# A pre-norm layer on eight cores: the pass over the rows redone, with keys and queries of the second head pair in it

## The chip, the cores and the metric

The kernel runs as one program on 8 cores of one Trainium2 chip. Each core holds one half (2048 rows) of one of the four sequences, and works alone. A time is the device time in microseconds (us) of the slowest core. TensorE (PE), VectorE (DVE), ScalarE (ACT), GpSimd (POOL) and SyncE (SP) run their own instruction streams and meet at semaphores; POOL and SP, and ACT at the start, issue DMAs.

## The reference

One transformer layer over x of shape 4 x 4096 x 1024, 16 heads of 64 columns, then a mixture of experts. Cut to what matters:

```python
n = _layernorm(x)
q, k, v = split(n @ w_qkv.T + b_qkv)              # 16 heads of 64
attn = softmax(q @ k.T / sqrt(1024))              # over 4096 rows
x = x + (attn @ v) @ w_o.T + b_o + n
n = _layernorm(x)
w = softmax of the 2 best of 8 router logits
x = x + sum_e w_e * (n @ W1_e * silu(n @ W3_e)) @ W2_e + shared expert of n
```

## The kernel before

A core needs keys and values for all 4096 rows of its sequence and queries for its own 2048. It works in three parts: a pass over the rows, the attention, and the experts. The heads go in eight pairs of 128 columns.

**The pass** (`proj_load`, `proj_pool`, `proj_pe`, `proj_act`, `proj_dve`, up to 164.4 us). The 4096 rows are 32 blocks of 128. SP loads a block into one of eight tiles `XT` (4 KB in each of 128 partitions), and waits for the normalisation of block k - 8 before it loads block k (L244, L245). DVE takes mean and variance of each block (L463 to L466), and then for four blocks at once the reciprocal root (`roots`, L473 to L479), which frees ACT. ACT normalises a block into `XLNB`, of which there are two (L415). PE transposes the block in eight matmuls (L324), and DVE (even blocks) and ACT (odd blocks) copy the result to `XH`, the transposed rows, which stay in SBUF.

PE's order is written out by hand, in stages s = 0 to 7. A stage transposes blocks 4s to 4s + 3, and from stage 1 on it then makes the products of the four blocks before (r = s - 1): keys of head pair 0 (`head_pair`, 8 matmuls of 512 columns, L332), values of pairs 0 and 1 in two groups (`values`, 16 matmuls of 256 columns each, L342), and for the first four r also queries of pair 0. Stage 7 makes r = 6 and r = 7. ACT's order is the same: in a stage it normalises and copies, always one block ahead, and then evacuates the products (L429, L434). So ACT has to pass `norm(4s + 4)` before it evacuates a product of stage s. `head_pair` has two PSUM banks: from the third product on PE waits until ACT has evacuated the one two before. Ahead of the first product PE waits for the weights `WKQ` and `WVP` of pair 0:

```python
        if s == 1:
            TE.wait_ge(S["wkq"][0], 32)
            TE.wait_ge(S["wvp"][0], 16)
```

POOL issues the weight loads, with a cast to bf16 on the way, in the order: keys and queries of pair 0, values of pairs 0 and 1, keys and queries of pair 1, values of pairs 2 and 3 (L252, L259; 2 x 256 KB, 512 KB, 2 x 256 KB, 512 KB as they land). All of them are on the same POOL queue. The rows of `WKQ` are 128 columns long, so one load has 1024 short pieces; a load of `WVP` has 1024 of twice that length. After them POOL casts the weights of the shared expert and of the experts to bf16 from DRAM to DRAM, one 1 MB DMA at a time (`cast_shared` 14 times, `cast_expert` 96 times). The first eight of the casts wait for the transposes, `tp` at 3k + 8.

**The guard.** Softmax needs a bound. For each pair, 128 queries out of every 512 are sampled (`sample_queries`, every fourth), multiplied with 8 samples of keys (`samples_pe`, two matmuls, L388), and DVE takes the maximum (`sample_max`, L522). For pair 0 these eight samples come behind the pass, each with its own wait for the maximum before it; after them `guard_pe` and `guard_dve` turn the maxima into `NEGG`, which attention waits for.

**The attention** has 1024 ticks, 128 for each pair (`attn_pe`, `attn_act`, `attn_dve`). In a tick PE makes scores of one tile (L388), ACT takes the exponential of one 128 x 1024 tile (L707), and every second tick PE makes the weighted sums (L662, L668) of two. In between, in every second tick, PE makes quanta of the units of the next pair, by the list of `pair_units`: queries and keys (L569, a quantum is one matmul of 512 columns), values (L583, a quantum is two matmuls of 256), samples and guard. `quota` spreads the quanta evenly over 63 ticks of the pair. In pair 0 that is 193 quanta: 32 for queries, 64 for keys, 64 for values, 33 for samples and guard.

**The experts** and the shared expert follow from 1252 us on. They aren't touched, but for the place in DRAM from which rows are loaded again (`XY`).

## Time and profile before

| | us |
|---|---|
| median of 3 runs | 2668.32 (2659.4 to 2670.86) |
| profiled execution | 2656.99 |
| its span, slowest core (5) | 2655.3 |
| spans of the 8 cores | 2605.9 to 2655.3 |

```profile
## 1 busy us (share of the span) xinstructions
PE 2456.6 (93%) x17393; PEld 1054.1 (40%) x17393; DVE 901.1 (34%) x1506; ACT 1363.3 (51%) x1451; POOL 406.6 (15%) x446
## 2 busy tenths in 40 slices
PE   4679999999999999899899997989889999999998
ACT  4559999999999999999231110011111111111111
PEclk9789999999999999999899999989899999999999
DMA  9966676757676765694640009742942773754272
```

The page gives the busy time of each engine and then the span in 40 equal slices of 66.4 us, each digit the busy share of a slice in tenths. The first two and a half slices are the pass: PE at 4 to 7 tenths, ACT at 4 to 5, the 16 DMA engines at 9. The next 16 are attention, with PE and ACT both at 9. PEclk is the TensorE clock that was granted, in tenths of 2.4 GHz.

### The profile page before, as it was taken

How to read it: one execution, taken by the hardware profiler on the slowest of the kernel's cores; microseconds unless marked ns; L12 is line 12 of the kernel's file. 1: busy time of each engine (PE TensorE's matmuls, PEld its weight loads, DVE VectorE, ACT ScalarE, POOL GpSimd, SP SyncE). 2: the span in 40 equal slices, each digit the busy share in tenths (PEclk: the TensorE clock that was granted, in tenths of full speed). 3: DMA queues.
4: the chain of work that ended last, by engine and by line, in shares of the span. 5: the costliest groups of instructions: out<-in, count | busy, mean ns of one | idle time of the engine just before them, and what ended most of it. 6: DMA issues, size and time to landing. Idle time of an engine off the chain costs nothing.

```text
span 2655.3 us, 47112 instructions; the slowest of 8 cores (2605.9 to 2655.3 us)
## 1 busy us (share of the span) xinstructions
PE 2456.6 (93%) x17393; PEld 1054.1 (40%) x17393; DVE 901.1 (34%) x1506; ACT 1363.3 (51%) x1451; POOL 406.6 (15%) x446
## 2 busy tenths in 40 slices
PE   4679999999999999899899997989889999999998
PEld 3423333333333332222564443434344444444443
DVE  6523434343434343444753221212112222222221
ACT  4559999999999999999231110011111111111111
POOL 1000000000000000000000001023223333333331
PEclk9789999999999999999899999989899999999999
DMA  9966676757676765694640009742942773754272
GB/s 227 167 112 105 112 112 112 111 106 112 112 112 113 112 112 104 124 199 115 205 149 5 1 8 297 228 126 35 313 124 36 226 226 66 196 181 82 37 219 32
DMA packets 95835, 343.14 MB, mean 129 GB/s; under 512 B 50416, under 2 KB 54928, under 8 KB 83376
## 3 DMA queue, kind: packets, MB, share of 16 engines
q0 software_dynamic: 71008, 265.67, 49.3%
q1 hardware_dynamic: 18368, 65.74, 7.9%
q10 hardware_dynamic: 6240, 8.72, 1.4%
q8 instruction: 148, 2.42, 0.4%
q14 instruction: 71, 0.58, 0.1%
HBM read 803.74 MB, written 161.48 MB: 364 GB/s over the span
## 4 chain that ended last, share of the span: by engine, by line
PE 63%; issue 12%; DMA 11%; ACT 10%; DVE 2%; DVEq 1%; ACTq 0%; SPq 0%; POOL 0%; POOLq 0%
PE PS L388 10%; ACT PT L707 9%; PE PS L1479 9%; PE PS L1494 9%; PE PS L1504 8%; PE PS L662 8%; PE PS L569 6%; DMA XBG<-x2s,TOKW 6%; PE PS L583 3%; PE PS L668 3%; DMA out<-YB 2%; DMA YB<-yscr 2%; PE PS L628 2%; PE PS L1019 1%; DMA XT<-x_kv 1%
## 5 line engine op out<-in xcount | busy, mean ns | idle before, releaser
L707 ACT ACTIVATE PT<-PS,NEGG 128x1024 bf16<-128x1024 f32 x1024 | 1077.5, 1135 | 31.2 <-PE PS L388 28.7
L1551 ACT ACTIVATE SILH<-PS 128x512 bf16<-128x512 f32 x156 | 93.2, 597 | 862.5 <-PE PS L1494 697.1
L388 PE MATMUL PS<-QP,KP 64*128 64x512 bf16 x2048 | 400.8, 387 | 33.5 <-ACT PT L707 32.0
L662 PE MATMUL PS<-PT,VA 128*32 128x512 bf16 x4096 | 315.9, 385 | 0.9 <-ACT PT L707 0.9
L1494 PE MATMUL PS<-W13S,XBT 128*128 128x512 bf16 x1248 | 303.5, 387 | 0.0
L1504 PE MATMUL PS<-W13S,XBT 128*128 128x512 bf16 x1248 | 298.3, 382 | 0.0
L1479 PE MATMUL PS<-W2S,HTB 128*128 128x512 bf16 x1248 | 282.1, 379 | 0.0
L388 PEld LDWEIGHTS PS<-QP,KP 64*128 64x128 bf16 x2048 | 103.0, 92 | 424.6 <-issue 423.9
L1580 DVE TENSOR_TENSOR SILH<-PS,SILH 128x512 bf16<-128x512 f32 x156 | 107.9, 692 | 452.0 <-PE PS L1504 345.7
L978 PE MATMUL PS<-XL2T,SW 128*128 128x512 bf16 x1024 | 222.8, 379 | 2.8 <-DVE HT L1113 2.8
L1367 POOL DMA_INDIRECT W13S<-w13b,IDX x156 | 156.4, 1002 | 407.5 <-PE PS L978 153.7
L668 PE MATMUL PS<-PT,onesb 128*32 128x512 bf16 x2048 | 200.0, 380 | 0.0
L569 PE MATMUL PS<-XH,WKQ 128*128 128x512 bf16 x672 | 192.0, 385 | 0.0
L1494 PEld LDWEIGHTS PS<-W13S,XBT 128*128 128x128 bf16 x1248 | 122.9, 100 | 143.8 <-issue 9.6
L1479 PEld LDWEIGHTS PS<-W2S,HTB 128*128 128x128 bf16 x1248 | 120.4, 98 | 138.2 <-issue 0.4
L1504 PEld LDWEIGHTS PS<-W13S,XBT 128*128 128x128 bf16 x1248 | 118.1, 99 | 121.5 <-issue 3.4
L1570 DVE COPY HTB<-PS 128x512 bf16<-128x512 bf16 x156 | 66.3, 425 | 263.0 <-PE PS L1473 231.1
L978 PEld LDWEIGHTS PS<-XL2T,SW 128*128 128x128 bf16 x1024 | 100.0, 98 | 122.4 <-issue 4.2
L1053 ACT ACTIVATE TH<-PS 128x512 bf16<-128x512 f32 x64 | 38.2, 597 | 185.3 <-PE PS L978 185.3
L1019 PE MATMUL PS<-SW,HT 128*128 128x512 bf16 x512 | 115.8, 389 | 14.8 <-DVE YB L1154 14.2
L284 POOL DMA_DIRECT2D w13b<-w13f x64 | 31.8, 496 | 596.9 <-DMA w13b<-w13f 596.9
L1374 POOL DMA_INDIRECT W2S<-w2b,IDX x78 | 77.1, 988 | 291.6 <-PE PS L1479 220.5
(160 smaller groups left out, 2024.4 us busy)
## 6 DMA issues: line engine op xcount, KB each, us to landing
w13b<-w13f POOLq DMA_DIRECT2D x64, 1024.0 KB, 9.2
w2b<-w2f POOLq DMA_DIRECT2D x32, 1024.0 KB, 9.2
XT<-x_kv SPq DMA_DIRECT2D x32, 512.0 KB, 14.1
wsb<-wsf POOLq DMA_DIRECT2D x14, 1024.0 KB, 9.4
SW<-wsb SPq DMA_DIRECT2D x14, 1024.0 KB, 41.3
XY<-x_kv SPq DMA_DIRECT2D x16, 512.0 KB, 13.2
yscr<-XY SPq DMA_DIRECT2D x16, 512.0 KB, 4.0
x2s<-XL SPq DMA_DIRECT2D x16, 512.0 KB, 2.9
```

The lines of the kernel that those rows point to most:

```text
L388: mm = TE.matmul(PS[:, b + a, :], K[64 * a:64 * a + 64, k:k + 128], Q[64 * a:64 * a + 64, q:q + 512], start=True, stop=True, tile_position ...
L569: mm = TE.matmul(unit_bank(E, u), E["WKQ"][:, n % 2, 1 if kind == "q" else 0, dc, :], E["XH"][:, dc, 512 * i:512 * i + 512], start=(dc == ...
L662: mm = TE.matmul(PS[32 * c:32 * c + 32, 4, :], V[:, j + d, o:o + 32], E["PT"][:, (g + d) % NPT, 512 * (c // 2):512 * (c // 2) + 512], star ...
L668: mm = TE.matmul(PS[32 * c:32 * c + 32, 5, :], E["onesb"][:, 0:32], E["PT"][:, (g + d) % NPT, 512 * a:512 * a + 512], start=(j == 0), stop ...
L707: AC.activation(E["PT"][:, g % NPT, :], PS[:, 2 * (g % 2):2 * (g % 2) + 2, :].rearrange("p a q -> p (a q)"), AF.Exp, bias=E["NEGG"][:, P:P ...
L978: mm = TE.matmul(PS[:, (2 * i + k) % 4, :], W[:, dc, k, o:o + 128], E[f"XL2T{t}"][:, dc, :], start=(dc == 0), stop=(dc == 7))
L1019: mm = TE.matmul(PS[:, second_bank(q), :], E[f"HT{t}"][:, hc, 128 * j:128 * j + 128], SW[:, r, o:o + 512], start=(hc == 0), stop=(hc == 15))
L1367: GP.indirect_dma_start(out=E[f"W13S{s}{c}"].rearrange("p a k h -> p (a k h)"), out_offset=None, in_=w13[c], in_offset=off(ap=E["IDX"][:, ...
L1479: mm = TE.matmul(PS[:, 4 + h, :], E["HTB"][:, hc, :], E[f"W2S{n % 2}{h}"][:, hc, :], start=(hc == 0), stop=(hc == 15))
L1494: mm = TE.matmul(PS[:, g % 2, :], E["XBT"][:, dc, :], E[f"W13S{s}{c}"][:, dc, 0, :], start=(dc == 0), stop=(dc == 7))
L1504: mm = TE.matmul(PS[:, 2 + g % 2, :], E["XBT"][:, dc, :], E[f"W13S{s}{c}"][:, dc, 1, :], start=(dc == 0), stop=(dc == 7))
L1580: VE.tensor_tensor(out=E["SILH"][:, g % 2, :], in0=PS[:, 2 + g % 2, :], in1=E["SILH"][:, g % 2, :], op=ALU.mult).then_inc(S["hm"], 1)
```

## The change

- **Two pairs in the pass.** `proj_pe` makes keys of pairs 0 and 1 for all rows, and queries of both for r < 4 (`pass_units`): four `head_pair` products for r = 0 to 3 and two for r = 4 to 7, ahead of both `values`; 24 in all instead of 12. `pair_units(0)` loses its four q and eight k units and keeps 97 of 193 quanta. The four `sample_queries` of pair 1 stand at the start of `attn_dve`.
- **The first wait.** At s = 1 PE waits for `wkq` of both pairs and for `WVP`.
- **Wider loads.** `x_kv` is laid out so that four blocks lie beside one another in a row. A load brings two blocks, 8 KB in each partition, in 16 loads instead of 32. Eight tiles `XT` now hold 16 blocks; load m waits for the normalisation of block 2m - 15.
- **Groups of blocks.** DVE takes the roots over groups of 2, 2, 4, 8, 8, 4 and 4 blocks instead of eight times 4; the copies of the group before stand among the statistics.
- **Samples among products.** The samples of pair 0 stand between the products of r = 5, 6 and 7.
- **Casts behind the rows.** POOL waits for load 13 of 16 and then casts without the waits for transposes.

```diff
@@ -27,12 +27,15 @@
 CF_REV, CF_IOTA, CF_PID, CF_RB = 0, 8, 48, 49
 NCONST = 11
 NPT = 5
+STATS = (2, 2, 4, 8, 8, 4, 4)
 
 
 def pair_units(p):
 
     q = [("q", s, 8) for s in range(4)]
     sg = [("s", i, 3 if i < 7 else 6) for i in range(8)] + [("g", 0, 3), ("g", 1, 3)]
+    if p == 0:
+        return [("v", i, 8) for i in range(8)] + sg
     if p < 6:
         return q + [x for i in range(8) for x in (("k", i, 8), ("v", i, 8))] + sg
     if p == 6:
@@ -86,7 +89,7 @@
 
 
 def declare(nc, E):
-    for nm, sh in (("x_kv", [4096, D]), ("wqT", [D, D]), ("wkT", [D, D]), ("wvT", [D, D]),
+    for nm, sh in (("x_kv", [1024, 4 * D]), ("wqT", [D, D]), ("wkT", [D, D]), ("wvT", [D, D]),
                    ("bq", [128, NP]), ("bk", [128, NP]), ("bv", [128, NP]), ("bor", [32, D]),
                    ("w13f", [16384, 2048]), ("w2f", [8192, 2048]), ("wsf", [3584, 2048]),
                    ("cf", [128, 128]), ("wr32", [128, 8, 8]), ("lt8", [128, 8, 8]),
@@ -113,8 +116,8 @@
     sb("TOKW", [128, NB, 2], I32, 256)
     sb("IDX", [128, NB], I32, 576)
     sb("ST", [128, 12], F32, 768)
-    sb("NVP", [128, 4], F32, 832)
-    sb("NAP", [128, 4], F32, 864)
+    sb("NVP", [128, 8], F32, 832)
+    sb("NAP", [128, 8], F32, 864)
     sb("NEGG", [128, 32], F32, 1024)
     sb("identf", [128, 128], F32, 1152)
     sb("slt", [128, 128], BF16, 1664)
@@ -157,7 +160,7 @@
     sb("LR", [128, 2, 512], BF16, kf + 161792)
     sb("HDS", [128, NP, 2048], BF16, kf + 163840)
     for i in range(8):
-        sb(f"XT{i}", [128, 1024], F32, kf + 163840 + 4096 * i)
+        sb(f"XT{i}", [128, 2, 1024], F32, kf + (163840, 112640)[i // 4] + 8192 * (i % 4))
 
     sb("BOR", [32, D], F32, kf + 98304)
     sb("EB", [32, D], F32, kf + 102400)
@@ -236,13 +239,22 @@
 
 
 
+def x_rows(E, k, n=1):
+
+    return E["d_x_kv"][128 * (k // 4):128 * (k // 4) + 128, D * (k % 4):D * (k % 4 + n)]
+
+
+def x_tile(E, k):
+    return E[f"XT{k // 2 % 8}"][:, k % 2, :]
+
+
 def proj_load(nc, E, S):
     SY = nc.sync
-    x3 = E["d_x_kv"].rearrange("(r p) d -> r p d", p=128)
-    for k in range(32):
-        if k >= 8:
-            SY.wait_ge(S["xn"], k - 7)
-        SY.dma_start(out=E[f"XT{k % 8}"][:], in_=x3[k]).then_inc(S["xin"][k % 8], 16)
+    for m in range(16):
+        if m >= 8:
+            SY.wait_ge(S["xn"], 2 * m - 14)
+        SY.dma_start(out=E[f"XT{m % 8}"].rearrange("p a d -> p (a d)"),
+                     in_=x_rows(E, 2 * m, 2)).then_inc(S["xin"][m % 8], 16)
     SY.dma_start(out=E["x2s"][2048:2176], in_=E["d_zpad"][:]).then_inc(S["pad"], 16)
 
 
@@ -290,16 +302,15 @@
     load_v(GP, E, S, 0)
     load_kq(GP, E, S, 1)
     load_v(GP, E, S, 1)
+    GP.wait_ge(S["xin"][5], 32)
     for k in range(NCAST_S):
-        if k < 8:
-            GP.wait_ge(S["tp"], 3 * k + 8)
         cast_shared(GP, E, S, k)
     GP.wait_ge(S["castS"], 16 * NCAST_S)
     for k in range(NCAST_E):
         n, i = divmod(k, 13)
         if i == 0 and n + 2 < 8:
             if n == 0:
-                GP.wait_ge(S["k0e"], 12)
+                GP.wait_ge(S["k0e"], 24)
             else:
                 GP.wait_ge(S["free"], UNO[n][0])
             load_kq(GP, E, S, n + 2)
@@ -325,11 +336,11 @@
                               E["XLNB"][:, k % 2, 128 * dc:128 * dc + 128], E["identb"][:])
         mm.then_inc(S["tp"], 1)
 
-    def head_pair(n, i, s):
+    def head_pair(n, p, i, s):
         if n >= 2:
             TE.wait_ge(S["k0e"], n - 1)
         for dc in range(8):
-            mm = TE.matmul(PS[:, 2 + n % 2, :], E["WKQ"][:, 0, i, dc, :],
+            mm = TE.matmul(PS[:, 2 + n % 2, :], E["WKQ"][:, p, i, dc, :],
                            E["XH"][:, dc, 512 * s:512 * s + 512], start=(dc == 0), stop=(dc == 7))
         mm.then_inc(S["k0"], 1)
 
@@ -344,6 +355,11 @@
                                start=(dc == 0), stop=(dc == 7))
         mm.then_inc(S["v0"], 1)
 
+    def sample(i):
+        TE.wait_ge(S["s0e"], 4 + i)
+        TE.wait_ge(S["k0e"], sum(len(pass_units(r)) for r in range(i)) + 1)
+        samples_pe(nc, E, 0, i).then_inc(S["s0"], 1)
+
     TE.wait_ge(S["idb"], 16)
     n = 0
     for s in range(8):
@@ -352,27 +368,34 @@
         if s == 0:
             continue
         if s == 1:
-            TE.wait_ge(S["wkq"][0], 32)
+            for p in range(2):
+                TE.wait_ge(S["wkq"][p], 32)
             TE.wait_ge(S["wvp"][0], 16)
         for r in (s - 1, s) if s == 7 else (s - 1,):
             TE.wait_ge(S["ted"], 2 * r + 2)
             TE.wait_ge(S["tea"], 2 * r + 2)
-            head_pair(n, 0, r)
-            n += 1
+            for p, i in pass_units(r):
+                head_pair(n, p, i, r)
+                n += 1
+            if r >= 6:
+                sample(3 * r - 16)
             values(2 * r)
-            if r < 4:
-                head_pair(n, 1, r)
-                n += 1
+            if r >= 5:
+                sample((0, 3, 6)[r - 5])
             values(2 * r + 1)
-    TE.wait_ge(S["k0e"], 12)
-    for i in range(8):
-        TE.wait_ge(S["s0e"], 4 + i)
-        samples_pe(nc, E, 0, i).then_inc(S["s0"], 1)
+            if r >= 5:
+                sample((1, 4, 7)[r - 5])
+    TE.wait_ge(S["k0e"], n)
     TE.wait_ge(S["const"], 16 * NCONST)
     TE.wait_ge(S["ng"], 1)
     guard_pe(nc, E, 0, 6).then_inc(S["gt"], 1)
     TE.wait_ge(S["ng"], 2)
     guard_pe(nc, E, 1, 7).then_inc(S["gt"], 1)
+
+
+def pass_units(r):
+
+    return [(p, i) for p in range(2) for i in range(2 if r < 4 else 1)]
 
 
 def samples_pe(nc, E, n, i):
@@ -409,10 +432,10 @@
     def norm(k):
         if k >= 32:
             return
-        AC.wait_ge(S["st"], k // 4 + 1)
+        AC.wait_ge(S["st"], next(i for i in range(len(STATS)) if k < sum(STATS[:i + 1])) + 1)
         if k >= 2:
             AC.wait_ge(S["tp"], k - 1)
-        AC.activation(E["XLNB"][:, k % 2, :], E[f"XT{k % 8}"][:], AF.Identity,
+        AC.activation(E["XLNB"][:, k % 2, :], x_tile(E, k), AF.Identity,
                       bias=E["NM"][:, k:k + 1], scale=E["RS"][:, k:k + 1]).then_inc(S["xn"], 1)
 
     def columns(k):
@@ -421,13 +444,13 @@
                       PS[:, k % 2, :].bitcast(BF16).rearrange("p (c q) -> p c q", c=8),
                       AF.Copy).then_inc(S["tea"], 1)
 
-    def head_pair(n, i, s):
+    def head_pair(n, p, i, s):
         AC.wait_ge(S["k0"], n + 1)
         if n == 0:
             AC.wait_ge(S["const"], 16 * NCONST)
-        dst = E["KP0"] if i == 0 else E["QP0"]
+        dst = E[f"KP{p}"] if i == 0 else E[f"QP{p}"]
         AC.activation(dst[:, 512 * s:512 * s + 512], PS[:, 2 + n % 2, :], AF.Identity,
-                      bias=E["bk" if i == 0 else "bq"][:, 0:1], scale=1.0).then_inc(S["k0e"], 1)
+                      bias=E["bk" if i == 0 else "bq"][:, p:p + 1], scale=1.0).then_inc(S["k0e"], 1)
 
     def values(n):
         AC.wait_ge(S["v0"], n + 1)
@@ -444,12 +467,10 @@
         if s == 0:
             continue
         for r in (s - 1, s) if s == 7 else (s - 1,):
-            head_pair(n, 0, r)
-            n += 1
+            for p, i in pass_units(r):
+                head_pair(n, p, i, r)
+                n += 1
             values(2 * r)
-            if r < 4:
-                head_pair(n, 1, r)
-                n += 1
             values(2 * r + 1)
 
 
@@ -458,23 +479,22 @@
     PS = E["PS"]
 
     def stats(k):
-        xt = E[f"XT{k % 8}"]
-        VE.wait_ge(S["xin"][k % 8], 16 * (k // 8 + 1))
-        VE.bn_stats(E["ST"][:, 0:6], xt[:, 0:512])
-        VE.bn_stats(E["ST"][:, 6:12], xt[:, 512:1024])
+        VE.wait_ge(S["xin"][k // 2 % 8], 16 * (k // 16 + 1))
+        VE.bn_stats(E["ST"][:, 0:6], x_tile(E, k)[:, 0:512])
+        VE.bn_stats(E["ST"][:, 6:12], x_tile(E, k)[:, 512:1024])
         VE.drain()
         VE.bn_aggr(E["MVR"][:, k % 8, :], E["ST"][:])
         VE.drain()
 
-    def roots(k):
+    def roots(k, n):
 
         i = k % 8
-        RS = E["RS"][:, k:k + 4]
-        VE.tensor_scalar(E["NVP"][:], E["MVR"][:, i:i + 4, 1], EPS, None, ALU.add)
-        VE.drain()
-        rstd_columns(VE, E["NVP"][:], RS, E["NAP"][:])
-        VE.drain()
-        VE.scalar_tensor_tensor(out=E["NM"][:, k:k + 4], in0=E["MVR"][:, i:i + 4, 0], scalar=-1.0,
+        RS = E["RS"][:, k:k + n]
+        VE.tensor_scalar(E["NVP"][:, 0:n], E["MVR"][:, i:i + n, 1], EPS, None, ALU.add)
+        VE.drain()
+        rstd_columns(VE, E["NVP"][:, 0:n], RS, E["NAP"][:, 0:n])
+        VE.drain()
+        VE.scalar_tensor_tensor(out=E["NM"][:, k:k + n], in0=E["MVR"][:, i:i + n, 0], scalar=-1.0,
                                 in1=RS, op0=ALU.mult, op1=ALU.mult)
         VE.drain().then_inc(S["st"], 1)
 
@@ -485,21 +505,26 @@
                        ).then_inc(S["ted"], 1)
 
     VE.memset(E["CMP"][:], 0.0)
-    for k in range(4):
-        stats(k)
-    roots(0)
-    for s in range(8):
-        for k in range(4 * s + 4, 4 * s + 8):
-            if k < 32:
-                stats(k)
-            if k % 2 == 0:
-                columns(k - 4)
-        if s < 7:
-            roots(4 * s + 4)
-    for s in range(4):
-        VE.wait_ge(S["k0e"], 2 * s + 2)
-        sample_queries(nc, E, 0, s).then_inc(S["s0e"], 1)
-    for i in range(8):
+    k = 0
+    for g, size in enumerate(STATS):
+        before = STATS[g - 1] if g else 0
+        for i in range(size):
+            stats(k + i)
+            if g == len(STATS) - 1 and i in (1, 3):
+                for s in (i - 1, i):
+                    VE.wait_ge(S["k0e"], 4 * s + 4)
+                    sample_queries(nc, E, 0, s).then_inc(S["s0e"], 1)
+            for c in range(k - before + i * before // size, k - before + (i + 1) * before // size):
+                if c % 2 == 0:
+                    columns(c)
+        roots(k, size)
+        k += size
+    for i in range(2):
+        VE.wait_ge(S["s0"], i + 1)
+        sample_max(nc, E, i).then_inc(S["s0e"], 1)
+    for c in range(32 - STATS[-1], 32, 2):
+        columns(c)
+    for i in range(2, 8):
         VE.wait_ge(S["s0"], i + 1)
         sample_max(nc, E, i).then_inc(S["s0e"], 1)
     guard_dve(nc, E, 0, 0, None)
@@ -722,7 +746,7 @@
     SY.wait_ge(S["qk"], 896)
     SY.dma_start(out=E["BOR"][:], in_=E["d_bor"][:]).then_inc(S["bor"], 16)
     for j in range(4):
-        SY.dma_start(out=E["XY"][:, j, :], in_=r3[j]).then_inc(S["xy"][j], 16)
+        SY.dma_start(out=E["XY"][:, j, :], in_=x_rows(E, j)).then_inc(S["xy"][j], 16)
     for k in range(2, 10):
         SY.dma_start(out=E["SW"][:, k, :], in_=ws[k]).then_inc(S["swl"][k], 16)
     post_sync(nc, E, S)
@@ -828,6 +852,8 @@
         VE.drain().then_inc(S["ee"], 1)
 
     VE.memset(E["LR"][:], 0.0)
+    for s in range(4):
+        sample_queries(nc, E, 1, s)
     for g in range(1024):
         p, tick = divmod(g, 128)
         P, j = divmod(g, 32)
@@ -1664,7 +1689,9 @@
     for c in range(8):
         b, hf = c // 2, c % 2
         m = dict(arrs)
-        m["x_kv"] = np.ascontiguousarray(np.roll(x[b], -2048 * hf, axis=0))
+        m["x_kv"] = np.ascontiguousarray(
+            np.roll(x[b], -2048 * hf, axis=0).reshape(8, 4, 128, 1024).transpose(0, 2, 1, 3)
+            .reshape(1024, 4096))
         in_maps.append(m)
     res = run_bass_kernel_spmd(nc, in_maps, core_ids=list(range(8)))
     out = np.empty((4, 4096, 1024), dtype=np.float32)
...
```

What is left out follows the same layout: `attn_sync` and `post_sync` read a block of rows through `x_rows`.

## Rows read from the trace of the kernel before

**Rows 1.** Windows: us, busy us of each engine (x instructions), PEclk, DMA share, GB/s.

```profile
0.00:164.40 164.40, 91.38 (x629) 59.72 (x631) 85.47 (x227) 69.46 (x77) 10.76 (x20) 0.83 0.91 178
171.20:282.20 111.00, 110.87 (x1045) 38.68 (x1037) 38.85 (x50) 109.92 (x102) 7.25 (x13) 1.00 0.67 110
```

**Rows 2.** Windows of the exponentials (L707) alone, in pair 7.

```profile
1125.00:1225.00 100.00, 100.00 (x100) 1.00 0.94 201
```

**Rows 3.** Waits, start to 170 us: engine, line, waited for; us, times, longest.

```profile
PE PS L324 <- ACT XLNB L415: 56.5, 23, 19.8
DVE ST L463 <- DMA XT<-x_kv: 28.9, 11, 5.4
```

**Rows 4.** Timeline of PE in the pass: start, us, engine, line, operation.

```profile
38.04 3.43 PE L332 MATMUL PS<-XH,WKQ 128*128 128x512 bf16 x8
...
46.53 0.61 PE L324 MATMUL PS<-identb,XLNB 128*128 128x128 bf16 x8
...
52.74 2.92 PE L332 MATMUL PS<-XH,WKQ 128*128 128x512 bf16 x8
...
112.48 3.62 PE L332 MATMUL PS<-XH,WKQ 128*128 128x512 bf16 x8
...
132.49 3.62 PE L332 MATMUL PS<-XH,WKQ 128*128 128x512 bf16 x8
...
145.12 0.39 PE L388 MATMUL PS<-QSAMP,KP 64*128 64x512 bf16 x2
```

**Rows 5.** The chain that ended last, in the pass: start, us, what.

```profile
41.47 1.75 PE PS L342 x16
43.22 1.73 PE PS L332 x8
```

**Rows 6.** Timeline of all engines at the last sample and the guard.

```profile
159.43 0.61 PE L388 MATMUL PS<-QSAMP,KP 64*128 64x512 bf16 x2 [1.48 <-DVE CM L522]
160.14 1.23 DVE L522 TENSOR_REDUCE CM<-PS 128x8 f32<-128x1024 f32 x1 [0.86 <-PE PS L388]
...
164.37 1.04 PE L388 MATMUL PS<-QP,KP 64*128 64x512 bf16 x4 [0.41 <-DVE NEGG L542]
```

**Rows 7.** Timeline of all engines: the roots of blocks 4 to 7, and ACT behind them.

```profile
27.22 0.17 DVE L473 TENSOR_SCALAR NVP<-MVR 128x4 f32<-128x4 f32 x1
...
30.19 1.24 ACT L415 ACTIVATE XLNB<-XT,NM,RS 128x1024 bf16<-128x1024 f32 x1 [5.96 <-DVEq L479]
```

**Rows 8.** Tile WKQ, start to 170 us: its first four loads.

```profile
DMA to landing us min/median/max: 20.1/27.0/42.8
```

**Rows 9.** Timeline of POOL: the last of those loads issued, and the first cast.

```profile
5.36 0.94 POOL L252 DMA_DIRECT2D WKQ<-wqT  x1
...
38.80 0.55 POOL L268 DMA_DIRECT2D wsb<-wsf  x1 [31.63 <-PE PS L324]
```

**Rows 10.** DMA queues, 8 to 14 us: packets, MB, share of 16 engines' time.

```profile
q1 hardware_dynamic: 387, 1.41, 76.7%
q0 software_dynamic: 398, 0.10, 18.2%
```

**Rows 11.** DMA queues, 26 to 32 us.

```profile
q1 hardware_dynamic: 389, 1.41, 73.9%
q0 software_dynamic: 405, 0.17, 24.1%
```

**Rows 12.** DMA queues, 20 to 26 us.

```profile
q0 software_dynamic: 1838, 0.64, 94.8%
```

**Rows 13.** DMA issues, whole span: tensors, engine, count, KB each, us to landing.

```profile
wsb<-wsf POOLq DMA_DIRECT2D x14, 1024.0 KB, 9.4
```

**Rows 14.** Timeline of POOL: the end of the casts for the shared expert, and of all casts.

```profile
211.20 0.91 POOL L252 DMA_DIRECT2D WKQ<-wkT  x1 [9.53 <-DMA wsb<-wsf]
...
1192.40 0.49 POOL L284 DMA_DIRECT2D w2b<-w2f  x1 [16.33 <-DMA w2b<-w2f]
1437.18 1.01 POOL L1381 DMA_INDIRECT XBG<-x2s,TOKW  x1 [244.29 <-issue]
```

More of the change, by code:

```diff
@@ L714, in attn_sync @@
     SY = nc.sync
-    r3 = E["d_x_kv"].rearrange("(r p) d -> r p d", p=128)
     ws = E["wsb"].rearrange("(s p k) d -> s p (k d)", p=128, k=2)
@@ L897, in post_sync @@
     SY = nc.sync
-    r3 = E["d_x_kv"].rearrange("(r p) d -> r p d", p=128)
     y3 = E["yscr"].rearrange("(r p) d -> r p d", p=128)
@@ L905, in post_sync @@
     for s in range(4, 8):
-        SY.dma_start(out=E["XY"][:, s, :], in_=r3[s]).then_inc(S["xy"][s], 16)
+        SY.dma_start(out=E["XY"][:, s, :], in_=x_rows(E, s)).then_inc(S["xy"][s], 16)
     for k in range(16):
@@ L913, in post_sync @@
             SY.wait_ge(S["yst"][k - 2], 16)
-            SY.dma_start(out=E["XY"][:, k - 2, :], in_=r3[k + 6]).then_inc(S["xy"][k - 2], 16)
+            SY.dma_start(out=E["XY"][:, k - 2, :], in_=x_rows(E, k + 6)).then_inc(S["xy"][k - 2], 16)
     SY.wait_ge(S["to"], 24)
```

## The prediction, on record before the changed kernel ran

> **What bounds the kernel now.** I read the cores first (the slowest is core 5, span 2655.3 us), then its span in windows of each engine. The reader is to see two regimes in [rows 1]. In the pass, 0 to 164.4 us, no engine is full: PE is busy 91.4 us, DVE 85.5, ACT 69.5, and the DMA engines have a share of 0.91. In attention PE and ACT are both full: from 171.2 to 282.2 us PE is busy 110.9 of 111.0 us and ACT 109.9, for 102 exponentials, 1.088 us a tick. Which of the two sets that pace is read from pair 7, which has fewer quanta: there 100 exponentials take 100.0 us [rows 2]. So ACT's floor is 1.00 us a tick, and in pair 0 PE is late by 0.09 us a tick.
>
> The waits say what the pass hangs on [rows 3]: PE waits 56.5 us for the normalisation, in 23 pieces, and DVE 28.9 us for rows to land. The timeline of PE [rows 4] shows how a stage is built: products of r = 0 from 38.0 to 46.5 us, then transposes, and the products of r = 1 from 52.7. The gap of 6.2 us between two sets of products is PE and ACT going hand in hand over four blocks, and it doesn't depend on how many products there are. There are six such gaps that matter here (before r = 1 to 6); r = 7 follows r = 6 directly.
>
> **The change, part by part.** I place everything by W, the moment at which PE begins the products of r = 0; before it is 38.0.
>
> *Products.* The first product behind a gap takes about 3.4 us for 8 matmuls [rows 4], 1.2 GHz, and later ones 1.73, 2.4 GHz; a group of values 1.75 [rows 5]. Changed: r = 0 to 3 have four head products and two groups of values, 3.4 + 3 x 1.73 + 2 x 1.75 = 12.1 us each, 48.4. r = 4 to 6 have 3.4 + 1.73 + 3.5 = 8.6 each, 25.9. r = 7 has no gap ahead of it: 7.0. With six gaps, 37.2, this is 118.5 us.
>
> *Samples.* Before, they stand behind the last product: 145.12 us [rows 4] to the end of the last reduction at 161.4 [rows 6], 16.3 us, each with its own wait. Now seven stand among products. From one sample to the next is 2.1 us (0.61 of matmuls and 1.48 of waiting [rows 6]), hardly more than the product that stands between them, so I charge only the matmuls; the first is recorded with 0.39 us [rows 4] and overlaps its neighbour, I take 0.33 each, 2.3 in all. Bounds: 0 and 3 us more, if the waits stick out by 0.4 each. The last sample with its reduction is 1.75 us. The guard behind it stays: 161.4 to 164.37, 3.0 us.
>
> *Groups of roots.* ACT takes `norm(4s + 4)` ahead of the evacuations, and this now needs a group of up to 8. For blocks 8 to 15 DVE is done while PE still waits for weights (below). For blocks 16 to 23, DVE has block 14's copy, one block's statistics (1.7 us), the roots (27.22 to 30.19, 3.0 us [rows 7]) and ACT a normalisation and a copy behind the transposes. That is some 7 us into r = 2, where PE has filled its two banks after 5.1: 2 us lost. In r >= 4 there are only two head products, both banks are free, nothing is lost. One more call of `roots` near the start puts DVE 3 us later, so the floor of W is 41. This is bounded by 0 and by 3 x 4 us if each of three groups held PE.
>
> Together attention's first scores come at W + 118.5 + 2.3 + 2 + 1.75 + 3.0 = W + 127.6; before they come at 164.4.
>
> *W.* PE now needs keys' and queries' weights of pair 1 too. Before, the last of these four loads landed 42.8 us after issue [rows 8], issued at 5.36 [rows 9]: 48.2 us, though nobody waited for it. That alone makes W 48.2. And the weights become later, because the row loads no longer leave gaps. In [rows 10] and [rows 11] both queues are backlogged: 387 row packets and 398 weight packets in 6 us, then 389 and 405. One for one, though a row packet carries 3.7 KB and a weight packet 0.25 KB. In [rows 12] SP was waiting for tiles: weights went 1838 packets in 6 us, 306 a us. Before, that regime came from 20 us on, since only 4 MB of rows fitted into the tiles. Now 8.4 MB fit, and loads 8 to 11 go as soon as blocks 1, 3, 5 and 7 are normalised, all before PE waits; then 12 loads, 12.6 MB, have no gap. At 1.41 to 1.58 MB in 6 us they end at 50 to 56 us; were wide pieces a fifth quicker than the mean of these two, at 44. I take 50. They are 12 x 128 = 1536 packets, if one piece of 8 KB is one packet, and 1536 weight packets go with them. Needed are 2 x 1024 for pair 0, 1024 for values, 2 x 1024 for pair 1: 5120. The remaining 3584 at 306 a us are 11.7 us. So W = 62. If 8 KB became two packets, 3072 would go along, and W = 57. Ends of W: 48 (nothing slower) to 68 (rows to 56 us).
>
> The Trainium skill, DMA: Bandwidth & Descriptors, section Queues, rings and completion order, says that an engine takes turns between queues by packets of typically 9 to 17 descriptors. With turns of that size the short weight pieces would go nine or more for each row piece, and W would be the floor of 41. The counts of [rows 10, 11] are against this. By the one the sum is 2664, by the other 2684.
>
> *Casts.* The first cast moves from 38.8 us [rows 9] to about 90 (load 13 needs block 11's normalisation at W + 19). The 14 casts ended at 211 before [rows 14]; now they end near 90 + 14 x 9.4 [rows 13] = 222. Pair 2's weights come right behind and are needed one pair into attention, near 320. The last expert cast is issued at 1192 and the next POOL work is at 1437 [rows 14]: a shift of 10 to 20 us is covered; without that cover it would be paid in full. What the casts give back is real: from r = 5 to r = 6 it took 20.0 us before [rows 4], where a gap and its products make 6.2 + 3.4 + 3.5 = 13.1, as rows came late beside casts. My sum from W has none of these 7 us.
>
> *Pair 0 of attention.* It has 97 quanta instead of 193, so PE's share of a tick falls below ACT's floor. 102 ticks go from 111.0 to 102.0 us: -9.0 (bounds 0 and -12, all 128 ticks with the cold start). Sample copies on DVE (four of 0.2 us) lie beside ticks in which DVE has little.
>
> *Sum.* 62 + 127.6 - 164.4 = +25.2; less 9.0: +16.2 us. On the profiled execution's own 2656.99 that is 2673.2. The median shown is 2668.32, 11.3 above it; I add the difference to the median: 2684.5.
>
> **The rivals.** Every one uses the same sum with another W or another gap.
>
> 1. *The weights are no later than before, or hardly.* W = 41 to 48: 41 + 127.6 - 164.4 - 9.0 = -4.8 and +2.4, thus 2664 to 2671. For it: how a DMA engine shares its time between 8 KB pieces and short ones no row shows. The Trainium skill's rule above, in DMA: Bandwidth & Descriptors, section Queues, rings and completion order, is this rival's end at the floor. Against: the one-for-one counts. I give 0.10 to W at the floor and 0.25 to values from there to 59.
>
> 2. *PE keeps its clock, and the pass becomes shorter: faster.* Four products in a row instead of two might leave PE at 2.4 GHz through the gap. Then seven first products take 1.73 instead of 3.4, 11.7 us less. With W = 41 the sum is -16.5, 2652. It decides on the other side from W = 44 downward. With W = 62 it only makes +4.5. Against: the clock falls in the gap, in which PE makes only four short sets of transposes, and the gap stays as long.
>
> 3. *The groups hold PE more.* If ACT holds each of r = 1 to 3 for 3 to 4 us, 10 us come on top: 2694.
>
> 4. *The gain in pair 0 is not there*, as when DVE or the queue of exponentials keeps 1.088: 2693.
>
> **How the numbers follow.** About 0.5% of 2668, 13.3 us, is what a measurement of this kernel can tell from no change. Slower by more than that needs W over 59, other terms as above; this is the forecast (0.42) together with rivals 3 and 4 (0.05 each): 0.52. Rival 1, and values of W between 48 and 59 (as with 4 KB packets), give no difference: 0.35. Rival 2 with an early W, or a DMA that gains so much from wide pieces that the gaps shrink too: 0.13. The range: W at 68 with one of rivals 3 and 4 in part gives 2697; at the lower end W at 41 with a part of the clock's 11.7 us gives 2660. The likeliest case's own range is 2679 to 2692.
>
> **What would show it.** In the changed profile, PE's first `head_pair` stands at W: 57 to 66 us if I am right, with PE idle from about 41, and the load of pair 1's queries lands just before it. If it stands before 50, the forecast is wrong. The distance from there to the first scores should be 126 to 130 us, and six gaps near 6.2. The exponentials of pair 0 should come at 1.00 us. The queues between 8 and 40 us should show as many weight packets as row packets.

## The result and the profile after

The changed kernel takes 2678.34 us (median of 9 runs, 2668.15 to 2688.06) against 2668.32; the ratio is 1.0063, with a 95% interval of 1.0034 to 1.0092. It is slower by 0.63%, or 16.8 us. (In some executions, whatever the kernel, one die runs at a lower clock: medians may hold such ones, the ratios leave them out and I compare by them, and of e5's profile, which is such a one, I read cores 4 to 7.)

The windows of the slowest core, again core 5 (us, busy us of PE, weight loads, DVE, ACT and POOL, PEclk, DMA share, GB/s), of the changed kernel:

```profile
0.00:187.60 187.60, 110.85 (x725) 66.90 (x726) 82.90 (x215) 78.70 (x89) 10.76 (x20) 0.92 0.77 162
187.60:1265.00 1077.40, 1023.69 (x9710) 337.97 (x9711) 439.76 (x559) 1064.82 (x1018) 62.06 (x114) 1.00 0.68 117
```

The pass ends at 187.6 us where it ended at 164.4 [rows 1]. PE is busy 19.5 us more in it, about the added products. The waits and PE's timeline of the changed kernel, in the pass, say where the rest is:

```profile
PE PS L343 <- DMA WKQ<-wqT: 16.7, 1, 16.7
DVE ST L483 <- DMA XT<-x_kv: 8.0, 1, 8.0
```

```profile
42.17 1.01 PE L335 MATMUL PS<-identb,XLNB 128*128 128x128 bf16 x8 [1.36 <-ACT XLNB L438]
59.89 8.90 PE L343 MATMUL PS<-XH,WKQ 128*128 128x512 bf16 x32 [16.72 <-DMA WKQ<-wqT]
68.63 3.66 PE L353 MATMUL PS<-WVP,XH 128*128 128x256 bf16 x32
72.13 0.61 PE L335 MATMUL PS<-identb,XLNB 128*128 128x128 bf16 x8
...
78.33 8.25 PE L343 MATMUL PS<-XH,WKQ 128*128 128x512 bf16 x32
...
96.12 6.13 PE L343 MATMUL PS<-XH,WKQ 128*128 128x512 bf16 x16
102.78 3.61 PE L343 MATMUL PS<-XH,WKQ 128*128 128x512 bf16 x16 [0.53 <-ACT KP L452]
...
182.96 0.39 PE L411 MATMUL PS<-QSAMP,KP 64*128 64x512 bf16 x2
...
187.59 1.04 PE L411 MATMUL PS<-QP,KP 64*128 64x512 bf16 x4 [0.41 <-DVE NEGG L567]
```

PE has transposed block 7 at 43 us and then stands for 16.7 us until the last load of pair 1's weights has landed (at 38.0 it went straight on before [rows 4]). From then on, up to r = 3, a stage is 32 matmuls of keys and queries, two groups of values, and a gap of 6.2 us with four sets of transposes; from r = 4 on it has 16 matmuls of keys. The DMA queues of the changed kernel, 20 to 26 us (packets, MB, share):

```profile
q1 hardware_dynamic: 247, 1.79, 89.3%
q0 software_dynamic: 247, 0.06, 10.7%
q10 hardware_dynamic: 248, 0.06, 4.8%
```

Three queues, one packet each in turn: rows (q1), weights (q0) and the constants that ACT loads (q10). That a turn is one packet, and not several from each queue, is seen in the start times of the single packets in this window: of the 247 row packets 243 begin 21 or 22 ns behind a weight packet. In the same window the weights moved 1838 packets before [rows 12]. The Trainium skill, DMA: Bandwidth & Descriptors, section Queues, rings and completion order, has the engine go round between queues, with typically 9 to 17 descriptors in a turn; in this trace a turn is one recorded packet, and the measurement decides. A row packet holds 7.2 KB in the mean (8 KB, with some of 4 bytes among them), a weight packet 0.25.

Attention gives something back: exponentials of pair 0, us, busy (count), PEclk, DMA share, GB/s, changed kernel:

```profile
194.40:305.40 111.00, 109.59 (x109) 1.00 0.66 108
```

109 in 111 us, 1.018 us a tick, where it was 102 [rows 1].

### The profile page after: what moved, and what is told of

It reads as the page before. It is cut to its first block, busy times and chain, and to the rows that moved or that the text cites. A ratio compares the mean times of both kernels' runs of the same rounds, so it can differ in the third digit from the quotient of the medians.

```text
span 2667.1 us, 47049 instructions; the slowest of 8 cores (2626.1 to 2667.1 us)
## 1 busy us (share of the span) xinstructions
PE 2455.8 (92%) x17393; PEld 1054.3 (40%) x17393; DVE 889.0 (33%) x1482; ACT 1366.2 (51%) x1463; POOL 406.7 (15%) x446
## 4 chain that ended last, share of the span: by engine, by line
PE 70%; ACT 12%; DMA 9%; issue 4%; DVE 3%; DVEq 1%; another core or an unknown queue 1%; ACTq 0%; POOL 0%; POOLq 0%; SPq 0%
ACT PT L732 11%; PE PS L1519 9%; PE PS L1504 9%; PE PS L411 8%; PE PS L1529 8%; PE PS L1003 7%; PE PS L687 7%; DMA XBG<-x2s,TOKW 6%; PE PS L594 5%; PE PS L608 3%; PE PS L693 3%; PE PS L1044 3%; PE PS L343 2%; PE PS L653 1%; DMA out<-YB 1%
## 5 line engine op out<-in xcount | busy, mean ns | idle before, releaser
L411 PE MATMUL PS<-QP,KP 64*128 64x512 bf16 x2048 | 400.7, 386 | 44.6 <-ACT PT L732 42.5
L594 PE MATMUL PS<-XH,WKQ 128*128 128x512 bf16 x576 | 163.5, 383 | 0.0
```

The source lines that it names most:

```text
L411: mm = TE.matmul(PS[:, b + a, :], K[64 * a:64 * a + 64, k:k + 128], Q[64 * a:64 * a + 64, q:q + 512], start=True, stop=True, tile_position ...
L594: mm = TE.matmul(unit_bank(E, u), E["WKQ"][:, n % 2, 1 if kind == "q" else 0, dc, :], E["XH"][:, dc, 512 * i:512 * i + 512], start=(dc == ...
```

## The experiments

For each run I also read, on all eight cores, when the first exponential begins; the mean over the cores is called *scores* here. It is 163.4 us before and 187.6 in the changed kernel, where the cores differ by under 2 us. The four edits tried first take apart the two things seen: late weights, and more products in the pass.

**e1, contiguous weights.**

```diff
-("wqT", [D, D]), ("wkT", [D, D]), ("wvT", [D, D])
+("wqT", [128, 8 * D]), ("wkT", [128, 8 * D]), ("wvT", [128, 8 * D])
...
-                     in_=E[nm].rearrange("(c p) e -> p c e", p=128)[:, :, 128 * n:128 * n + 128]
+                     in_=E[nm][:, 1024 * n:1024 * n + 1024]
```

> The changed kernel with the three projection weights laid out in DRAM so that a load brings contiguous pieces of 4 KB (keys, queries) or 8 KB (values) for each partition, instead of 1024 pieces of 128 or 256 columns; same bytes, same order, nothing else. Theory A (pair 1's weights are late because short pieces take turns one for one with row pieces of 8 KB): 5 loads are then 640 packets, not 5120, so they land before 30 us, PE's first product moves from 59.9 us to the floor that DVE's roots set, 43 to 45 us, the first scores come near 172 instead of 187.6, and the time falls by 14 to 17 us, to a ratio to before of about 1.000. Rival B (bytes: rows and weights share the bandwidth, whatever the pieces): first product stays at 56 to 60 us, time within 3 us of the changed kernel's.

Measured: 1.0055 (1.0026 to 1.0084). PE's first product came at 42.5 us, so the lateness was one of pieces and not of bytes: B is out, though the time alone, hardly below the changed kernel's, would fit it. Scores fell only to 182.4, not to 172. The gain went into a new wait. PE, and then ACT, of this run:

```profile
42.46 4.84 PE L343 MATMUL PS<-XH,WKQ 128*128 128x512 bf16 x16
58.50 5.32 PE L343 MATMUL PS<-XH,WKQ 128*128 128x512 bf16 x16 [11.20 <-ACT KP L452]
```

```profile
54.16 1.24 ACT L438 ACTIVATE XLNB<-XT,NM,RS 128x1024 bf16<-128x1024 f32 x1 [12.76 <-DVEq L499]
55.31 1.00 ACT L443 ACTIVATE XH<-PS 128x1024 bf16<-128x1024 bf16 x1
57.67 0.69 ACT L452 ACTIVATE KP<-PS,bk 128x512 bf16<-128x512 f32 x1 [1.36 <-DMA bv<-bv]
```

ACT waits 12.8 us for the roots of blocks 8 to 15 (a group of eight), then 1.4 us for a constant, and only then evacuates. PE has two banks and stops after two products. This is the hold that the prediction had set to nothing because the weights covered it. (A wait that ends while PE stands in another one costs nothing and is not seen; I call the later one its cover.) The wait for the constant is another matter: in the changed kernel the last constant landed at 42.9 us (core 5), here at 57.6. Not the weights' lateness hid it, the long weight pieces made it late.

**e2, pair 1 back among the ticks; e3, both edits.**

```diff
-    if p == 0:
-        return [("v", i, 8) for i in range(8)] + sg
...
-            for p in range(2):
-                TE.wait_ge(S["wkq"][p], 32)
+            TE.wait_ge(S["wkq"][0], 32)
...
-    return [(p, i) for p in range(2) for i in range(2 if r < 4 else 1)]
+    return [(0, i) for i in range(2 if r < 4 else 1)]
```

> The changed kernel with keys and queries of pair 1 put back among the attention ticks of pair 0 (193 quanta), and no wait for pair 1's weights; all else of the change stays. Theory A (the move itself costs: 12 products of 1.73 us in the pass, where PE sets the end, against some 7 us that pair 0's ticks give back): first product near 55 us (values' weights, which landed at 54.5), 127.7 - 20.8 = 107 us from there to the first scores, so scores near 162; pair 0's ticks back at 1.088 us; in all 25.5 us less in the pass and 6.5 more in attention, 19 us less than the changed kernel: ratio to before 0.998 to 1.000. Rival C (the move pays, and the loss comes from groups, casts and wide loads): the time is not below the changed kernel's.

> Both edits together: pair 1 back among the ticks and the weights in contiguous pieces. Theory A: first product at 43 to 45 us, first scores near 151, that is 13 us before those of the kernel before; with attention as before the time is 12 to 14 us below the kernel before: ratio 0.995. Rival B (bytes, not pieces): as the run with pair 1 back alone.

Measured: e2 0.9972 (0.9937 to 1.0008), scores 156.7, first product at 54.5 on the slowest core behind the values' weights (53.7 in the mean, where the changed kernel has 60.0). That is 0.9% below the changed kernel: the move itself costs, C is out. In the mean of the cores the way from first product to scores was 103.0 us instead of 127.7. Attention took 1090.2 us from first to last exponential, against 1083.4 in the changed kernel: 6.8 us that the move gives back, for 31 that it costs at the scores (24.7 on the way, 6.3 in the first product). e3: 0.9972 (0.9940 to 1.0003), scores 156.0: again the contiguous weights brought the first product to 42 us and almost nothing after it. The time is the one that B had forecast, but for B the first product would have stayed at 54.

**e4, the kernel before with contiguous weights.**

> The kernel before with the weights in contiguous pieces alone. There PE did not wait for them (first product at 38.0 us behind the transposes). Theory A: first product stays at 38; the row loads lose their short-piece neighbours between 20 and 50 us, which is of no use until the rows run late at 96 us beside the casts; ratio 0.998 to 1.001. Rival: if short pieces also delayed the rows of the first 50 us, the second to fourth stage come earlier and the ratio is near 0.995.

Measured: 1.0033 (0.9998 to 1.0068), and scores 171.5 instead of 163.4. Both expectations missed, to the other side. The queues of this run, 8 to 14 us:

```profile
q0 software_dynamic: 233, 0.47, 54.7%
q1 hardware_dynamic: 233, 0.85, 45.3%
q10 hardware_dynamic: 240, 0.06, 4.6%
```

One for one again, now with long weight pieces: the rows get 233 packets and 0.85 MB, where they had 387 and 1.41 MB [rows 10]. The first product moved from 38 to 46.5 us. With turns by piece, a queue with longer pieces gets more of the engines' time: the weights have 54.7% of it here and had 18.2% [rows 10].

**e5, contiguous weights and groups of at most four.**

```diff
-STATS = (2, 2, 4, 8, 8, 4, 4)
+STATS = (2, 2, 4, 4, 4, 4, 4, 4, 4)
```

> The changed kernel with contiguous weights and with DVE's roots in groups of 2, 2 and then seven times 4 instead of groups up to 8. In the run with contiguous weights alone PE began at 42.5 us, made two products, and then waited 11.2 us for ACT, which stood before the normalisation of block 8. Theory A (that wait is the group of 8: W and the group cover one another, and each alone is worth little): first product near 43, no wait over 3 us behind it, first scores 42.5 + 127.7 = 170 us, and the time 11 to 17 us below the changed kernel's: ratio 0.999 to 1.002. Rival D (ACT waits for rows that have not landed, not for the group): the 11 us wait stays, scores near 183, ratio 1.005.

Measured: 1.0061 (1.0035 to 1.0086); scores 186.4 (mean of cores 4 to 7). The wait stayed at 11.9 us, though ACT now had its roots. ACT of core 5:

```profile
45.73 1.24 ACT L438 ACTIVATE XLNB<-XT,NM,RS 128x1024 bf16<-128x1024 f32 x1 [5.05 <-DVEq L499]
46.88 1.00 ACT L443 ACTIVATE XH<-PS 128x1024 bf16<-128x1024 bf16 x1
57.73 0.69 ACT L452 ACTIVATE KP<-PS,bk 128x512 bf16<-128x512 f32 x1 [9.85 <-DMA bv<-bv]
```

So neither A nor D: ACT had its roots at 45.7 us instead of 54.2, and PE stood all the same. `head_pair` on ACT waits for all eleven constants, of which it needs two. They are on ACT's queue, in short pieces, and take turns with 8 KB row pieces and the long weight pieces too; the last, of 4 KB, landed at 57.6 us. The groups of four even cost 4 us against e1: PE waits 2.0, 1.7 and 1.9 us for ACT in r = 1, 2 and 3, where in e1 it waits only once, 0.55 us.

**e10, the same with a semaphore for the two biases.**

```diff
-        if n == 0:
-            AC.wait_ge(S["const"], 16 * NCONST)
+        if n == 0:
+            AC.wait_ge(S["kqb"], 32)
```

> The changed kernel (both pairs in the pass) with contiguous weights, groups of 4 and the biases' own semaphore. In the run without the last edit PE stood 11.9 us behind its first two products, and ACT waited 9.9 us of that for the last constant load. Theory F (late weights, groups of 8 and late constants cover one another; only all three together give the gain): first product 42 us, no wait over 2.5 us behind it, first scores 170 to 173; 15 us below the changed kernel; ratio 1.000 to 1.002. Rival G (a fourth cover appears behind these): the time stays at 1.005.

Measured: 1.0019 (0.9991 to 1.0048), scores 175.2 (expected 170 to 173). The first product is at 43.2 us on the slowest core and no wait behind it is over 2.3. The three edits together are worth 12.4 us of scores, the weights alone 5.2, weights and groups 1.2: theory F in its numbers, with the correction that late constants came with the long weight pieces. G has a rest of truth: groups of four hold PE by 0.7 to 2.3 us in each of r = 0 to 3 (5.4 us in all).

**e7, rows in pieces of 4 KB.**

```diff
+        for a in range(2):
+            SY.dma_start(out=E[f"XT{m % 8}"][:, a, :],
+                         in_=x_rows(E, 2 * m + a)).then_inc(S["xin"][m % 8], 16)
```

> The changed kernel with each row load of two blocks issued as two DMAs of one block each, pieces of 4 KB instead of 8 KB; same bytes, same tiles, same waits. Theory A (one for one): twice as many row packets pass before PE stops, so 3072 instead of 1536 weight packets go with them, and the last weight load of pair 1 lands 4 to 6 us earlier: first product at 54 to 56 us instead of 59.9; queues between 14 and 38 us show about 390 weight packets in 6 us instead of 240. The time falls by 2 to 5 us, hardly to be told. Rival B (bytes): first product at 59 to 61 us and 240 weight packets in 6 us.

Measured: 1.0110 (1.0052 to 1.0168), scores 189.0. The queues at 20 to 26 us:

```profile
q1 hardware_dynamic: 422, 1.55, 81.2%
q0 software_dynamic: 420, 0.10, 17.6%
```

The counts are as A says, 420 instead of 247. Yet the first product did not come earlier: 60.1 us on the slowest core, 61.7 in the mean. The rows moved 1.55 MB in 6 us instead of 1.79; from 8 to 38 us it was 7.69 MB instead of 8.57. So they took turns with the weights for longer: the last piece of the twelve row loads went at 54.8 us instead of 52.0 (in the changed kernel's core 5). The half of the expectation on turns is shown, the half on W fell.

**e11, the casts as before.**

```diff
-    GP.wait_ge(S["xin"][5], 32)
     for k in range(NCAST_S):
+        if k < 8:
+            GP.wait_ge(S["tp"], 3 * k + 8)
```

> The changed kernel with the first eight casts gated by transposes, as before, instead of all behind row load 13. This prices the cast edit alone. Theory (casts hide beside rows only while the row tiles are ahead): the first cast goes at 38 us, while the weights of pair 1 are still landing behind the same POOL queue's order, so the first product moves by 0 to 3 us; the rows of blocks 24 to 31 are ahead by 16 blocks and don't become late; casts of the shared expert end near 205 instead of 220; time within 4 us of the changed kernel's. Rival: rows come late again as in the kernel before, a stage grows by 5 to 8 us, ratio 1.009.

Measured: 1.0078 (1.0042 to 1.0114), scores 190.0, 2.4 us later than in the changed kernel, with the first product at 61.7 on the slowest core. So the cast edit is worth some 2 us, all of it ahead of the first product: from there to the scores it is 127.7 us in the mean, as in the changed kernel. Rows did not come late.

**e12, the move alone, on the kernel before.**

```diff
-            head_pair(n, 0, r)
-            n += 1
-            values(2 * r)
-            if r < 4:
-                head_pair(n, 1, r)
-                n += 1
+            for p, i in pass_units(r):
+                head_pair(n, p, i, r)
+                n += 1
+            values(2 * r)
```

> The kernel before with one part of the change alone: keys and queries of pair 1 are made in the pass (24 products, four for r = 0 to 3 and two for r = 4 to 7) and taken out of pair 0's ticks, PE waits for both pairs' weights ahead of the first product. Row loads, groups of four, casts and the samples behind the pass stay as before. Theory A: first product at 48 us (the late load as it lands before), 24.8 us for the added products, 5 to 9 us of them in the time in which rows were late before; samples still 16 us behind the pass: first scores 163.4 (mean of the cores before) + 10 + 25 - 7 = 191 us, 3 us later than in the changed kernel; attention 7 us shorter; ratio 1.006 to 1.009. So the move would be the whole loss, and the other edits (which make the weights later but hide the samples) would sum to about nothing. Rival C (the loss is in the other edits): scores at or below 180, ratio 1.000 to 1.003.

Measured: 1.0084 (1.0049 to 1.0118), first product at 49.8 us (mean of the cores; PE waits 9.2 to 12.4 us for `WKQ`), scores 194.1. The move is the whole loss; all other edits of the change together bring the scores 6.5 us forward. C is out once more.

**e6, e8, e9, a kernel that beats both.** All three have pair 0 alone in the pass, contiguous weights, groups of at most four, and pair 1's weights loaded behind row load 13. e8 and e9 also put PE's products between the sets of transposes:

```diff
+    for k in range(36):
+        s, j = divmod(k, 4)
+        r = s - 1
+        if k < 32:
+            transposes(k)
...
+        unit = stage_units(r)[j]
```

> Pair 1's products among the ticks, contiguous weights, groups of 4, and the weights of pair 1 and of the values of pairs 2 and 3 loaded behind row load 13 (they are needed only in attention). Theory A: first product 40 to 43 us, first scores 107 us later less the group's wait, near 146; against 157 in the run without the small groups; attention as in the kernel before (1088 us from first to last exponential): ratio 0.992 to 0.994. Rival D (rows late, not groups): scores stay near 157, ratio 0.997.

> As the run with pair 0 alone, contiguous weights and groups of 4, and in addition PE's products stand between the transposes of the next four blocks (one product or group of values behind each set of eight transposes; ACT's order to match), and the samples stand in the last stage. This tests what the gap of 6.2 us is worth: it is PE idle while ACT normalises. Theory A (the gap is latency of the order, not work): a stage becomes as long as DVE's share, 11.2 us (four statistics at 1.7, roots 3.0, two copies), against 14 to 15 now: first scores near 130 us, ratio 0.985 to 0.989. Rival E (ACT is full: four normalisations, two copies and the evacuations, 9.5 us, plus waits): stages of 13 us, scores near 140, ratio 0.990.

e6: 0.9946 (0.9917 to 0.9975), scores 149.1 (expected 146). e8: 0.9959 (0.9935 to 0.9982), scores 154.3, far from 130: it has no gap of 6.2 us, but a stage was as long as ever. PE of e8:

```profile
86.17 0.61 PE L333 MATMUL PS<-identb,XLNB 128*128 128x128 bf16 x8 [2.84 <-ACT XLNB L453]
...
100.35 0.61 PE L333 MATMUL PS<-identb,XLNB 128*128 128x128 bf16 x8 [3.09 <-ACT XLNB L453]
```

14.2 us from stage to stage. Neither theory: DVE had the copy of a block, which waits for its transposes, ahead of the fourth statistics and the roots, and the roots free the next transposes. That is a loop through three engines (DVE idle 2.6 us before the copy in each). And ACT waited 11.4 us for the last constant. e9 takes both away:

```diff
+            if before == 4:
+                if i == 1:
+                    columns(k - 4)
+                continue
...
         roots(k, size)
+        if before == 4:
+            columns(k - 2)
```

> The interleaved kernel with two more edits. First, ACT's evacuation of the first product waits for the two bias loads alone, by a semaphore of their own, and not for all eleven constant loads: in the interleaved run ACT waited 11.4 us for the last constant. Second, DVE takes the roots of a group before it copies the last even block of the group before, and the other copy after two statistics: in the interleaved run every stage was still 14 us, as the fourth statistics and the roots stood behind a copy that waits for a transpose (DVE idle 2.3 to 2.8 us a stage). Theory F (constants and that order made the loop): the second set of transposes follows at 43 us, not 52; stages of 11 to 12 us; first scores 128 to 134 us instead of 155; ratio 0.984 to 0.989. Rival E (ACT is full): stages stay at 13 to 14 us, scores at 146, ratio 0.992.

Measured: 0.9891 (0.9847 to 0.9936), scores 129.1, second set of transposes at 40.7 us. DVE of e9 now works without a gap of more than 0.4 us; the roots of three groups:

```profile
64.25 0.17 DVE L514 TENSOR_SCALAR NVP<-MVR 128x4 f32<-128x4 f32 x1
...
75.20 0.17 DVE L514 TENSOR_SCALAR NVP<-MVR 128x4 f32<-128x4 f32 x1
...
86.48 0.17 DVE L514 TENSOR_SCALAR NVP<-MVR 128x4 f32<-128x4 f32 x1
```

A stage is 11.0 to 11.3 us, DVE's own sum. Theory F holds, E is out. The scores are 34 us before those of the kernel before, and attention takes as long (1089 us from first to last exponential on core 4); the time is 29 us below, 1.09%, and the interval of 17 to 41 us holds these 34. In the profiled executions less of it arrives: from the last exponential to the end it is 1402.2 us in the mean of the cores, before 1379.9, and the slowest core ends only 13 us earlier. This part scatters from run to run (1372.1 in e3, 1394.9 in e12), and no run shows what of the 22 us is the edit's.

## Why the prediction was right, and where not

The time was forecast as 2684.5 (+16.2) and is 2678.3 by the median and +16.8 by the ratio. Step by step:

- **W.** Forecast 62, measured 59.9 on core 5 (59.3 to 60.7 on all). The mechanism, pieces taking turns one for one, is seen in the counts of the changed kernel and turned round in e4. That its size came out is in part luck, for two counts in the step were wrong and stood against each other. The twelve row loads did have a gap: SP issued the last two of them at 38.5 and 42.0 us, when ACT had normalised blocks 5 and 7, and by then the engines had all but run out of row pieces. The weights ran nearly alone for some 4 us. The queues of the changed kernel there:

```profile
q0 software_dynamic: 1413, 0.49, 74.7%
q1 hardware_dynamic: 121, 0.84, 43.5%
```

So when the last of the 1536 row pieces went, at 52.0 us (forecast 50), some 3390 weight pieces had gone with them, not 1536. On the other side 5120 were not enough. The values of pairs 2 and 3, loaded behind pair 1's queries, ran beside them, and some 5980 of all 6144 pieces had gone when PE began. The last 2580 took 7.9 us, where the forecast had 3584 in 11.7. (Nor was 1.58 MB in 6 us a rate of the rows: all queues together moved that in the window of [rows 11], the rows 1.41.) The side estimate that 4 KB packets give W = 57 was wrong: e7 has such packets and its first product at 60.1.
- **From W to the scores.** Forecast 127.6, measured 127.7. Most terms hold: four head products 8.1 to 8.7 us (8.6), gaps 6.2 and the last two 5.8, the end from last sample to scores 4.6 (4.75). But the hold at r = 2 was not what I had called it. From its first product to its values r = 2 takes 10.1 us and r = 1 8.1, the forecast 2 us; of these PE waited only 0.53 for ACT (the line at 102.78). The rest is clock: granted 0.50 until 101.2 us, the first twelve matmuls of r = 2 came every 0.427 us, in r = 1 only the first six, and the others every 0.216. The same stood in r = 4 and r = 6, whose two products took 6.0 and 6.1 us instead of the 5.1 of the sum, and against that the products of r = 0 to 3 took 1.4 us less in all than the sum gives them with its 2 us of hold. So the fit to 0.1 us is luck.
- **Groups of roots.** That groups of eight cost nothing at blocks 8 to 15 was right only as long as W was late: in the changed kernel ACT has those roots at 53.3 us, 6.6 before PE starts. In e1, without that cover, ACT waits 12.8 us for them. The prediction has no term for the constants, and needed none: they are late only with contiguous weights (e1, e5).
- **Pair 0.** Forecast -9.0, measured -6.5 in attention on core 5 (1088.3 to 1081.8 us between first and last exponential), -5.9 in the mean of the cores. The term was too large: with 97 quanta ACT's tick is 1.018 us, not the 1.000 of pair 7.
- **Casts.** Covered, as forecast: pair 2's weights are issued at 228.1 us, and PE's first product with them, at 321.8, has no wait ahead of it. e11 prices the edit at 2.4 us. But the prediction laid the 7 us that a stage lost before r = 6 to the casts beside the rows; in e11 the casts are back beside the rows and the way from first product to scores is no longer for it, so the wider loads, sixteen blocks ahead, are enough to save them.
- **The sum on core 5.** +23.2 at the scores, -6.5 in attention, and -4.9 from the last exponential to the end, on which no step stood: 11.8 for that core, 16.8 by the ratio over all runs, with an interval of 9 to 25. I can't tell whether the last is the change's doing. That 16.2 met 16.8 so closely is luck too: the forecast had 2 us too much at the scores and 2.5 too much gain in attention.

Of the rivals, the first (weights hardly late) is out by W, and with it its lower end, which rested on the Trainium skill, DMA: Bandwidth & Descriptors, section Queues, rings and completion order: turns of 9 to 17 pieces, which the trace does not show. The argument against it was weaker than it looked, though: if both queues had turns of that size, the counts would be equal too. It is the start times of the single packets that settle it. The second (PE keeps its clock) is out: the four products of r = 1 took 8.25 us and not four times 1.73, and started at 1.2 GHz as before (granted clock 0.50 from 77.3 to 80.7 us). The mean granted clock of the pass, 0.83 before and 0.92 now, says little of this: the first matmuls of r = 0 came every 0.427 us too, in a stretch that is listed at 1.00. The third and fourth did not come in their full size.

What this says of the change: pair 1's products were moved from ticks in which PE was late by 0.09 us, where they cost 7 us in all, to a stretch in which PE, ACT and DVE wait on one another, where each of the 12 stands in the chain with 1.73 us and needs weights 11 us before they land (e12: +31 us at the scores, 8 back).

## What to carry to other kernels

Work moved from one engine-bound stage to a latency-bound one costs its whole length there, though no engine is full; first break the loop (order on each engine so that nothing that frees the next step stands behind a wait for this one), then move work in. Loads that start together share by pieces, not by bytes: long pieces get a tensor in early, but at the price of what shares the engines with it (e4: 8 us later at the scores); so start what is not urgent later, and let the first consumer wait for just the constants it reads. And when a wait disappears, look for what comes next, and for what the edit itself has made late: contiguous weights took 17 us off the first product and 5 off the scores, because the roots came at 54.2 us in that run and the last constant, which had landed at 42.9, at 57.6.

## What the hardware showed that I had not expected

Three queues shared the engines one for one, piece by piece, with pieces from 0.25 to 8 KB: 247, 247 and 248 packets in 6 us in the changed kernel. A constant of 4 KB, issued at 9.5 us in e5 (core 5), landed 48.1 us later; in the changed kernel, issued at the same time, 33.4 us later. From 8 to 38 us, beside short pieces, the rows moved 8.57 MB in pieces of 8 KB and 7.69 in pieces of 4 KB.
